# Attention scores over 64 rows and contexts in blocks of 32 columns, in a fused attention and mixture-of-experts kernel

**Profiler page.** The page is one execution under the profiler, slowest core; times in us unless marked ns, Lnnn a source line. Parts: engine busy times, 40 slices in busy tenths (PEclk is TensorE's granted clock), DMA queues, the critical chain, the costliest instruction groups (busy, mean ns, idle before and its releaser), DMA issues.

```text
span 1061.3 us, 19404 instructions
## 1 busy us (share of the span) xinstructions
PE 855.5 (81%) x6119; PEld 781.6 (74%) x6119; DVE 684.9 (65%) x2676; ACT 438.1 (41%) x1086; POOL 435.1 (41%) x464
## 2 busy tenths in 40 slices
PE   5999998879849987698878888699886998789910
PEld 2869988769739886587867887688875887678910
DVE  7837897597634666666867866478675776545312
ACT  4434553332304652544533552445542535454500
POOL 4101011610500263563646556264663726473056
PEclk8999998999869999899998998799997999989965
DMA  9993100210235243352442453324634643457322
GB/s 291 415 364 84 41 18 23 80 40 2 80 120 152 71 142 100 116 160 77 130 136 75 143 184 98 115 85 153 185 105 123 189 127 91 132 170 235 87 60 74
DMA packets 117686, 134.52 MB, mean 127 GB/s; under 512 B 14560, under 2 KB 89424, under 8 KB 117584
## 3 DMA queue, kind: packets, MB, share of 16 engines
q1 hardware_dynamic: 104056, 107.01, 31.9%
q0 software_dynamic: 12288, 25.19, 7.7%
q10 hardware_dynamic: 1240, 1.08, 0.4%
HBM read 136.49 MB, written 58.74 MB: 184 GB/s over the span
## 4 chain that ended last, share of the span: by engine, by line
PE 62%; DVE 18%; issue 7%; DMA 5%; POOL 3%; ACT 2%; SPq 1%; DVEq 0%; POOLq 0%; ACTq 0%
PE bank L1734 17%; PE bank L1609 8%; PE bank L1719 5%; PE bank L1721 4%; PE bank L1720 4%; PE bank L1786 3%; PE bank L1700 2%; DMA xs<-xs_d 2%; PE bank L1598 2%; DMA w<-ys_d,idx 2%; PE bank L1599 2%; PE bank L1600 2%; DVE rem L935 2%; POOL xs_d L791 1%; PE bank L1615 1%
## 5 line engine op out<-in xcount | busy, mean ns | idle before, releaser
L625 ACT ACTIVATE hid<-bank,wb 128x256 f32<-128x256 f32 x456 | 180.5, 474 | 286.3 <-PE bank L1721 286.2
L783 POOL DMA_INDIRECT w<-ys_d,idx x192 | 185.3, 965 | 166.0 <-DMA ys_d<-ysb 110.3
L1734 PE MATMUL bank<-wb,hid 128*128 128x128 f32 x1824 | 232.7, 282 | 7.2 <-issue 7.2
L1734 PEld LDWEIGHTS bank<-wb,hid 128*128 128x128 f32 x1824 | 223.3, 198 | 18.1 <-issue 17.0
L791 POOL DMA_INDIRECT xs_d<-xh,idx x192 | 189.6, 987 | 111.2 <-issue 52.0
L1719 PE MATMUL bank<-xT_hi,wb 128*128 128x256 f32 x456 | 146.0, 320 | 42.7 <-issue 41.3
L1721 PE MATMUL bank<-xT_lo,wb 128*128 128x256 f32 x456 | 136.4, 299 | 0.0
L1720 PE MATMUL bank<-xT_hi,wb 128*128 128x256 f32 x456 | 136.3, 299 | 0.0
L607 ACT ACTIVATE hid<-bank,bias 128x512 f32<-128x512 f32 x128 | 85.0, 688 | 117.9 <-PE bank L1600 117.8
L1236 DVE TENSOR_TENSOR xT_lo<-bank,xT_hi 128x256 fp32r<-128x256 f32 x114 | 47.3, 419 | 132.5 <-ACT xT_hi L632 115.2
L1719 PEld LDWEIGHTS bank<-xT_hi,wb 128*128 128x128 f32 x456 | 94.3, 207 | 49.2 <-issue 47.7
(11 more groups left out here) (275 smaller groups left out, 1431.5 us busy)
## 6 DMA issues: line engine op xcount, KB each, us to landing
wb<-pk_d SPq DMA_DIRECT2D x114, 514.0 KB
wb<-pk_d SPq DMA_DIRECT2D x114, 320.0 KB
xs<-xs_d SPq DMA_DIRECT2D x114, 128.0 KB
ys_d<-ysb SPq DMA_DIRECT2D x114, 128.0 KB, 1.9
xs_d<-xs SPq DMA_DIRECT2D x2, 4608.0 KB, 27.4
ys_d<-xs SPq DMA_DIRECT2D x2, 4608.0 KB, 34.8
pk_d<-wb SPq DMA_DIRECT2D x12, 512.0 KB, 3.2
raw<-in_L_ffn_w SPq DMA_DIRECT2D x4, 1024.0 KB, 7.7
```

The source lines that it names most:

```text
L625: ins = A.activation(hid[s % 2][:, f, 0:W], bank[(2 * s + i) % NH_PS][:, (f % 2) * W:(f % 2 + 1) * W], ACT.Gelu, bias=wb1[s % 2][:, 2 * F ...
L783: G.indirect_dma_start(out=gy[:, t % RING, k], out_offset=None, in_=ys_d[r % 2][:, :], in_offset=bass.IndirectOffsetOnAxis(ap=idx[r % 2][: ...
L1734: ins = T.matmul(ys_ps[:, t * D:(t + 1) * D], hid[s % 2][:, f, t * P:(t + 1) * P], wb2[s % 2][:, f * D:(f + 1) * D], start=(f == 0), stop= ...
```

**Starting point.**

| what | before |
|---|---|
| median of 3 runs | 1065.82 us |
| profiled execution, its own time | 1063.03 us |
| profiled execution, its span | 1061.3 us |
| TensorE matmul busy | 855.5 us (81%) |
| VectorE busy | 684.9 us (65%) |
| ScalarE busy | 438.1 us (41%) |
| GpSimd busy | 435.1 us (41%) |
| chain that ended last | PE 62%, DVE 18%, issue 7%, DMA 5% |
| mean granted TensorE clock | 0.913 of full speed |

**Reference program.**

```python
energy = norm(x, axis=-1); topk_idx = top_k(energy, 27)     # 27 tokens of each batch are queries
q = (x[topk_idx] @ Wq.T + bq).reshape(B, 27, 16, 8)         # 16 heads of 8 features
kk = (x @ Wk.T + bk).reshape(B, 256, 16, 8)
v = (x @ Wv.T + bv).reshape(B, 256, 16, 8)
attn = softmax(einsum('bqhd,bshd->bhqs', q, kk) / sqrt(8))
ctx = einsum('bhqs,bshd->bqhd', attn, v).reshape(B, 27, 128)
out_sel = ctx @ out_w.T + out_b                             # other tokens get the mean of x
```

**Patch.** The scores of a chunk contract over the 64 partitions that hold its 8 heads, in place of all 128; the chunks are issued in the order 0, 2, 1, 3, so that neighbours use different halves of the partitions. The block-diagonal queries have half the columns. The context product is split in four blocks of 32 output partitions, each with the 108 columns of its own four heads, so that the picked product is 128 x 108 in place of 128 x 432. Two smaller masks are made once from `heads`.

```diff
+    HP = P // 2
+        heads2 = sb("heads2", [P, NH // 2, TOP])
+        heads4 = sb("heads4", [P, HC, TOP])
-        qbd = [carve(NH * TOP).rearrange("p (h q) -> p h q", q=TOP) for _ in range(2)]
+        qbd = [carve(2 * QC).rearrange("p (h q) -> p h q", q=TOP) for _ in range(2)]
-        picked = carve(NH * TOP).rearrange("p (h q) -> p h q", q=TOP)
+        picked = carve(QC).rearrange("p (h q) -> p h q", q=TOP)
...
-                own(V.tensor_tensor(qbd[b % 2][:], qT[:, 0:TOP].unsqueeze(1).to_broadcast([P, NH, TOP]),
-                                    heads[:], ALU.mult), dve_qbd)
+                own(V.tensor_tensor(qbd[b % 2][:], qT[:, 0:TOP].unsqueeze(1).to_broadcast([P, NH // 2, TOP]),
+                                    heads2[:], ALU.mult), dve_qbd)
...
-                own(V.tensor_tensor(picked[:], a_ps[:, 0:NH * TOP].rearrange("p (h q) -> p h q", q=TOP),
-                                    heads[:], ALU.mult))
+                own(V.tensor_tensor(picked[:], a_ps[:, 0:QC].rearrange("p (h q) -> p h q", q=TOP),
+                                    heads4[:], ALU.mult))
...
+            for t, n in ((heads2, 2), (heads4, 4)):
+                own(V.tensor_reduce(t[:], heads[:].rearrange("p (c h) q -> p h q c", c=n), X, ALU.add))
...
-                for c in range(CH):
+                for c in (0, 2, 1, 3):
+                    rows64 = slice(c // 2 * HP, (c // 2 + 1) * HP)
                     ins = T.matmul(
                         (a_ps, m_ps)[c // 2][0:QC, (c % 2) * S:(c % 2 + 1) * S],
-                        qbd[b % 2][:].rearrange("p h q -> p (h q)")[:, c * QC:(c + 1) * QC], kT[b % 2][:],
-                        start=True, stop=True)
+                        qbd[b % 2][rows64].rearrange("p h q -> p (h q)")[:, (c % 2) * QC:(c % 2 + 1) * QC],
+                        kT[b % 2][rows64, :], start=True, stop=True)
...
-                T.matmul(a_ps[:, 0:NH * TOP], v[b % 2][:, 0], pT[:, 0], start=True, stop=False)
-                pe.wait_ge(act_pT, b + 1)
-                T.matmul(a_ps[:, 0:NH * TOP], v[b % 2][:, 1], pT[:, 1], start=False, stop=True).then_inc(pe_cx, 1)
+                for a in range(TB):
+                    if a == 1:
+                        pe.wait_ge(act_pT, b + 1)
+                    for c in range(CH):
+                        cols32 = slice(c * HC * HD, (c + 1) * HC * HD)
+                        ins = T.matmul(a_ps[cols32, 0:QC], v[b % 2][:, a, cols32], pT[:, a, c * QC:(c + 1) * QC],
+                                       start=(a == 0), stop=(a == TB - 1))
+                ins.then_inc(pe_cx, 1)
```

**Effect.** The edit saved 2.5% of the run time.

The changed kernel takes 1036.95 us (median of 4 runs, 1034.55 to 1040.37) beside 1063.68 us of the kernel before (4 runs, 1060.91 to 1067.06). The ratio is 0.975, with a 95% interval of 0.9704 to 0.9796: 26.6 us less, between 21.7 and 31.5.

What follows compares the result with a forecast made beforehand. The prediction took TensorE to set the pace in the attention slots. Picking 11 us, spreading of queries 1, scores 5 and contexts nothing summed to 17 us less: 1049 us, between 1030 and 1064.

Steps and rivals of the forecast that it cites:

- the 2 us that it took off for the picking: Between contexts and results: of 13 us saved on VectorE, 11 counted, since part of the wait reappears behind another engine.
- The picking on VectorE: Between contexts and results, two operations fall to 327 and 411 ns: 0.83 us less a batch, 11 us counted.
- The half-wide spreading of queries: Spreading of queries, half as wide: about 0.2 us saved a batch, mostly off the path, counted as 1 us.
- The scores: TensorE's eight score passes gain only if chunks on different row halves overlap; full overlap 0.65 us a batch, half counted, 5 us.
- The contexts: TensorE's four context passes of 432 columns become sixteen of 108: the same columns in all, counted as nothing.
- The way to a slower kernel: TensorE's short passes cost more than their columns: 19 us against a gain of 12, 1073 us; slower by over 0.5%: 0.10.
- TensorE sets the pace: In the slots that hold attention, TensorE's pieces follow one another in the chain of waits, attention stages among them.
- the strongest rival: Short TensorE passes at 0.145 us each, from 108-column transposes, make the kernel slower: 1073 us; slower by over 0.5%: 0.10.

**Why the prediction was right, and which term was too small.**

The prediction said 1049 us, 17 us less, in a range of 1030 to 1064. The direction held, and 1036.95 us lies in the range; the gain was 26.6 us. Its mechanism was right on VectorE. On TensorE it was right in kind for the scores and wrong for the contexts. It was also lucky in part: had all 16 batches given what their slots gain at the full clock, 35.8 us, the time would have been 1028 us, just below the range; about 9 us were lost for which the prediction had no term beyond the 2 us that it took off for the picking.

**The main cause.** Passes that use different parts of TensorE's array run at the same time. The sixteen context passes of a batch take 0.51 us where the four wide ones took 1.53 (0.58 and 1.71 where TensorE had stood idle before), and the eight score passes 1.05 us where they took 1.73. With the same passes all put on one part of the array (the lower 64 rows, the lowest 32 output partitions) the stages took 1.60 and 1.90 us, and the kernel 1069.41 us, 0.35% slower than before (0.06 to 0.65%). So the overlap is worth 30.3 us (24 to 36 by the two intervals together), more than the whole gain of 26.6: without it the change loses, though VectorE's work is as short. The Trainium skill says the same in "TensorE: Matmul & The Clock Gate", Part 3, on packing small matmuls: tiles at different positions of the array run concurrently. The trace agrees, with sixteen passes of 262 ns each in 0.58 us. The narrower picking is the second cause: with it left wide, the rest of the change gave 13.7 us less (7 to 21).

**The picking on VectorE.** The prediction estimated 0.83 us less a batch, 13 us, and counted 11, as part of the wait would come back behind another engine. The picking went from 1.57 to 0.60 us, 0.97 us less, and the slot that holds it became 0.96 us shorter (median): none came back in such a slot at the full clock. TensorE's wait for it fell from 14.8 to 1.7 us. (On the prediction's own line the first of its two estimates is 331 ns and not 327, which leaves its 0.83 us as it is.) With the picking narrowed alone the kernel took 9.2 us less (0.9914); with it left wide in the changed kernel the ratio was 0.9879 in place of 0.975. The half-wide spreading of queries, counted as 1 us, took 386 ns in place of 610 and shortened no slot by more than 0.02 us.

**The scores.** The prediction gave full overlap three passes of eight, 0.65 us a batch, and counted half, for no row showed overlap: 5 us. The stage became 0.68 us shorter, what the prediction called full overlap; with both halves of the work on one half of the rows it was 1.90 us. But the sixteen output passes behind it, which go back to the whole array, took 2.00 us in place of 1.80, so that 0.47 us were left in the slot, 7.5 us in all.

**The contexts: the term that was mis-sized.** "The same columns in all, and I count nothing for them" was the step that failed. The same columns take 1.60 us when all blocks lie on the same 32 output partitions, and 0.51 us when the four blocks lie on four groups of 32, side by side. The term was not 0 but about 0.80 us a batch, 12.8 us in all: 1.02 us less in the stage, and 0.20 us lost to the output passes behind. The prediction saw that overlap was the question for the scores and did not ask it for the contexts, where the same diff sets up four parts and not two.

**The way to a slower kernel** that was named, short passes that cost more than their columns, did not come, and its price was misread. The 0.145 us for a pass of 108 columns came from eight transposes of 1.16 us at 524.27 us of the trace before, and the granted clock there was at its half level (0.50 from 521.6 to 525.0 us). At the full clock the same eight take 0.74 us, as here at 363.78 us (chain of waits, 363 to 366 us):

```profile
363.78 0.74 PE bank L1796 x8
```

That is 0.092 us a pass, less than the 0.107 of a quarter of a wide pass. Even on one part of the array the sixteen context passes took 1.60 us, 0.10 each, beside 1.53 us for the wide ones. The price that is real is another: the full-size passes that follow narrow ones take 0.2 us longer. With that, the slots with scores and with contexts were 0.39 and 0.28 us longer on one part of the array than before, 10.7 us over 16 batches where the prediction had 19.

**Why not 36 us.** The three slots of a batch that the change touches are 0.47, 0.80 and 0.97 us shorter at the full clock, 35.8 us in all if every batch gives them; 9.2 us did not reach the end. Kernels with one part of the change, with two, and with all passes on one part of the array each miss 4 to 12 us, so the loss does not scale with what is saved. The traces show where most of it lies. Between the two traces of the changed kernel and of the one before, 8.5 us are missing: 4.7 in slots in which one of them has a stretch with TensorE's granted clock at half, most of which carry no part of the change, and 3.7 in slots at the full clock that carry a part; in the six of these that gained least, VectorE or a transfer ended last, so that TensorE's shorter stage helped little. "TensorE sets the pace", as the prediction said, thus holds for most of these slots and not for all. All variants have a lower mean granted clock (0.904 to 0.908, before 0.913); for the changed kernel that is 12 us more at the half level, worth up to 6 us. Why the clock is lower was not tested by a run and stays open. The context blocks alone measured as nothing (0.9963 to 1.0012) though their slots gained 0.81 us each: of the 12.5 us missing between those two traces, 10.2 lie in slots with a stretch at the half clock.

**What to carry to other kernels.**

When a product wastes rows or columns of the array on zeros or on entries that are thrown away, ask first whether its pieces can be put on different row halves or output partition groups with neighbours in the program on different parts; counting columns hides that gain. Count the price of the return to full-size passes (0.20 us each time here), and let the narrower result shorten what reads it. Before a price is taken from a row, look up the granted clock at its time: here a row at the half clock gave the strongest rival a price that did not hold. And measure parts together as well as alone: three parts that gave 3.9, 1.3 and 9.2 us gave 26.6 together, since each kernel missed 4 to 12 us that did not grow with its parts.

**What the runs showed of the hardware.**

- Float32 passes on four groups of 32 output partitions overlap: sixteen passes of 108 columns took 0.51 to 0.58 us, and 1.60 us where all go to the same 32 partitions. On two row halves, eight passes of 256 columns took 1.05 us, and 1.90 us on one half.
- Going back from the narrow parts to the whole array costs the next sixteen full passes 0.2 us (2.00 against 1.80 us). It is there also when all the narrow passes are on one part (1.98 us), and in the kernel before behind its passes with 28 output columns (1.98 us), so it belongs to the change of shape and not to the overlap. It lies at the first of the sixteen: behind the contexts at 408.6 us of the changed kernel, its weight load started 185 ns after the last narrow pass had started, where in the kernel before it started together with the last wide pass. The Trainium skill, "TensorEngine Tiling (Array Packing)", Key Properties, has a rule for it: a change of the tiling mode drains the engine. The trace agrees with a cost of that kind, 0.2 us.
- Slots that carry no part of the change agree in the traces before and after to 0.04 us in 40 of 44 cases where the granted clock is full in both, and differ by up to 1.7 us where it is half in one; a part worth 0.5 us a batch is read far better from such slots than from the whole time.
